# Constant matmuls in two waits of TensorE, and expert tiles finished in pairs

### What does this kernel compute?

```python
mod = (silu(c) @ wmod).reshape(8, 6, 1, 128)          # sa, ca, ga, sb, cb, gb
h = layernorm(x) * (1 + ca) + sa                      # x: 8 x 1024 x 128, float32
lifted  = tanh(relu(h @ Wl1 + bl1) @ Wl2 + bl2)
x_trans = relu(concat(h, lifted) @ Wf1 + bf1) @ Wf2 + bf2
Bm, Cm = x_trans @ W2 + b2, x_trans @ W3 + b3         # 16 wide
delta = softplus(x_trans @ W1 + b1)
dA = exp(-celu(delta[..., None] * A))                 # 128 x 16 for each token
h_new = dA * state + x_trans[..., None] * delta[..., None] * Bm[..., None, :]
x = x + ga * einsum('bln,bldn->bld', Cm, h_new)
h = layernorm(x) * (1 + cb) + sb
idx, gates = argmax and largest softmax of (h @ Wr + br)   # 8 experts
x = x + gb * gates * (gelu(h @ W1[idx] + b1[idx]) @ W2[idx] + b2[idx])
```

### What does the change do?

Three matmuls of the identity with 256 columns of constants, into a PSUM bank whose content is done with, are put at slot 8.03, ahead of the third replication batch, and four at slot 9.2, ahead of the ranks. They wait until VectorE has taken what was in that bank. In the second stage the weights and biases of an expert lie in one row, copied by one instruction into a ring of 6 and fetched one turn earlier; the two products of a pair of tiles go to one of three banks, and bias, gate and residual are applied to the pair by three instructions in place of six. The loop over tiles begins two tiles later and has as many rounds as before.

```diff
-    reps=(1.31, 3.18, 8.04, 10.76), summed=(17.44, 17.72, 17.73, 17.74), turn=-34.04, ...
+    warm=(8.03, 9.2), reps=(1.31, 3.18, 8.04, 10.76), summed=(17.44, 17.72, 17.73, 17.74), turn=-34.04, ...
...
+                def warm(times):
+
+                    e.wait_ge(tanh_arg, min(c.n + 3, NCH) if c.static() else c.n + 3)
+                    for _ in range(times):
+                        e.matmul(ps_0[:, 0:2 * P], ident, consts[:, C_SEL:C_SEL + 2 * P], start=True, stop=True)
...
+                    warm=[lambda: warm(3), lambda: warm(4)], turn=turn, z1=z1, ...
...
-        TILES = dict(total=NT, slots=TILE_SLOTS, ring=RING, loop_from=6, rounds=(NT - 9) // RING,
+        TILES = dict(total=NT, slots=TILE_SLOTS, ring=RING, loop_from=8, rounds=(NT - 9) // RING,
...
-        y_banks = (ps_o, ps_x, ps_d[3], ps_d[2])
+        y_banks = (ps_o, ps_x, ps_d[3])
...
                 def second():
                     e.wait_ge(hid_ready, t.n + 1)
-                    e.wait_ge(w2s_ready, t.n + 1)
-                    if t.has(4):
-                        e.wait_ge(v_y, 2 * t.n - 7)
+                    if t.has(6):
+                        e.wait_ge(v_y, t.n - 5 - t.q % 2)
+                    at = t.q % 2 * D
...
                 def fetch():
                     x = expert_of(t)
-                    if t.has(4):
-                        e.wait_ge(v_y, 2 * t.n - 7)
-                    e.tensor_copy(w1s[:, t.q % 4, :], ffn1[:, bass.ds(x, 1), :].rearrange("p o f -> p (o f)"))\
-                        .then_inc(w1s_ready, 1)
-                    if t.has(4):
-                        e.wait_ge(y_psum, t.n - 3)
-                    e.tensor_copy(w2s[:, t.q % 4, :, :], ffn2[:, bass.ds(x, 1), :, :].rearrange("p o f d -> p (o f) d"))\
-                        .then_inc(w2s_ready, 1)
+                    if t.has(WRING):
+                        e.wait_ge(y_psum, t.n - 5)
+                        e.wait_ge(v_y, t.n - 5 - t.q % 2)
+                    e.tensor_copy(ws[:, t.q % WRING, :], ffn[:, bass.ds(x, 1), :].rearrange("p o f -> p (o f)"))\
+                        .then_inc(ws_ready, 1)
+
+                if t.q % 2 == 0:
+                    return [(-13, fetch)]
+                pair = slice(t.q - 1, t.q + 1)
...
-                    e.tensor_tensor(ys[:, t.q, :], ys[:, t.q, :], xs[:, t.q, D:2 * D], ALU.add).then_inc(y_ready, 1)
-
-                return [(-9, fetch), (6.8, finish_1), (7.4, finish_2), (8, finish_3)]
+                    e.tensor_tensor(ys[:, pair, :], ys[:, pair, :], xs[:, pair, D:2 * D], ALU.add)\
+                        .then_inc(y_ready, 2)
+
+                return [(-13, fetch), (6.8, finish_1), (7, finish_2), (7.2, finish_3)]
```

More of the change, by code:

```diff
@@ L48 @@
 SOFTPLUS_CLAMP = 30.0
-W1C = F + FC + D
+B1 = 2 * F
+B2 = B1 + FC
+WC = B2 + D
+WRING = 6
 C_ID = 0
@@ L91 @@
 TENSOR_SLOTS = dict(
-    reps=(1.31, 3.18, 8.04, 10.76), summed=(17.44, 17.72, 17.73, 17.74), turn=-34.04, z1=-29.77, z2=-24.33, z3=-21.18,
+    warm=(8.03, 9.2), reps=(1.31, 3.18, 8.04, 10.76), summed=(17.44, 17.72, 17.73, 17.74), turn=-34.04, z1=-29.77, z2=-24.33, z3=-21.18,
     z4=-19.28, z5=-15.09, zb=11.27, zc=-13.45, s=13.45, turn_h2=27.49, back_h2=29.16, logits=39.69, ranks=41.23,
@@ L207, in build @@
         br = sb("br", [P, E])
-        ffn1 = sb("ffn1", [P, E, W1C])
-        ffn2 = sb("ffn2", [P, E, FC, D])
+        ffn = sb("ffn", [P, E, WC])
         ct = sb("ct", [P, B])
@@ L270, in build @@
         tile_w = sb("tile_w", [P, 5, NT])
-        tile_expert = sb("tile_expert", [P, NT + 3], I32)
-        tile_start = sb("tile_start", [P, NT + 2], I32)
+        tile_expert = sb("tile_expert", [P, NT], I32)
+        tile_start = sb("tile_start", [P, NT], I32)
         room = u[:, :, :, :].rearrange("p k q c -> p (k q c)")
@@ L292, in build @@
         assert taken[0] <= NK * NQ * CH
-        w1s = x_in[:, :, :].rearrange("p c t -> p (c t)")[:, 0:4 * W1C].rearrange("p (q f) -> p q f", q=4)
-        w2s = x_in[:, :, :].rearrange("p c t -> p (c t)")[:, 4 * W1C:4 * (W1C + F)]\
-            .rearrange("p (q f d) -> p q f d", q=4, f=FC)
+        ws = x_in[:, :, :].rearrange("p c t -> p (c t)")[:, 0:WRING * WC].rearrange("p (q f) -> p q f", q=WRING)
+        assert WRING * WC <= NCH * J * D and RING % WRING == 0 and WRING % 2 == 0 and F == FC * D
         setup_room = row[:, :, :, :].rearrange("p q j r -> p (q j r)")
@@ L393, in build @@
         xst_ready = sem("xst_ready")
-        w1s_ready = sem("w1s_ready")
-        w2s_ready = sem("w2s_ready")
+        ws_ready = sem("ws_ready")
         hid_psum = sem("hid_psum")
@@ L417, in build, with y_bank @@
         N_W = 13
-        y_banks = (ps_o, ps_x, ps_d[3], ps_d[2])
+        y_banks = (ps_o, ps_x, ps_d[3])
+        def y_bank(t):
+            return y_banks[t.q // 2 % 3]
         def load_ring(e, table, at, limit):
@@ L475, in _ @@
             e.dma_start(x_in[:, 2:NCH, :], a["x"][2:NCH].rearrange("c p t -> p c t")).then_inc(x_here[2], 16)
[L476 to L479, removed]
+            e.dma_start(ffn[:, :, F:B1].rearrange("p e (f d) -> p e f d", f=FC), a["ffn_W2"]).then_inc(ffn_in, 16)
+            e.dma_start(ffn[:, :, 0:F], a["ffn_W1"]).then_inc(ffn_in, 16)
+            e.dma_start(ffn[:, :, B1:B2], a["ffn_b1"]).then_inc(ffn_in, 16)
+            e.dma_start(ffn[:, :, B2:WC], a["ffn_b2"].rearrange("(o e) d -> o e d", o=1)
                         .to_broadcast([P, E, D])).then_inc(ffn_in, 16)
@@ L489, in _ @@
             e.wait_ge(pad_sent, 16 * E)
-            before, start_of = picker(e, tile_start, 2, 4, E * REGION - P)
+            before, start_of = picker(e, tile_start, 0, 4, E * REGION - P)
             def tile_load(t):
@@ L639, in gelu @@
                     ins = e.activation(hid[:, t.q % 2, f, :], (ps_0, ps_1)[t.q % 2][:, f * P:(f + 1) * P], ACT.Gelu,
-                                       bias=w1s[:, t.q % 4, F + f:F + f + 1])
+                                       bias=ws[:, t.q % WRING, B1 + f:B1 + f + 1])
                 ins.then_inc(hid_ready, 1)
@@ L789, in chunk_steps @@
                     reps=[lambda k=k: reps(k) for k in range(NK)], summed=[lambda k=k: summed(k) for k in range(NK)],
-                    turn=turn, z1=z1, z2=z2, z3=z3, z4=z4, z5=z5, zb=zb, zc=zc, s=s, turn_h2=turn_h2, back_h2=back_h2, logits=logits,
+                    warm=[lambda: warm(3), lambda: warm(4)], turn=turn, z1=z1, z2=z2, z3=z3, z4=z4, z5=z5, zb=zb, zc=zc, s=s, turn_h2=turn_h2, back_h2=back_h2, logits=logits,
                     ranks=ranks, turn_o=turn_o)
@@ L804, in first @@
                     e.wait_ge(xst_ready, t.n + 1)
-                    e.wait_ge(w1s_ready, t.n + 1)
+                    e.wait_ge(ws_ready, t.n + 1)
                     if t.has(2):
@@ L809, in first @@
                         ins = e.matmul((ps_0, ps_1)[t.q % 2][:, f * P:(f + 1) * P],
-                                       w1s[:, t.q % 4, f * P:(f + 1) * P], xst[:, t.q % 2, :], start=True, stop=True)
+                                       ws[:, t.q % WRING, f * P:(f + 1) * P], xst[:, t.q % 2, :], start=True, stop=True)
                     ins.then_inc(hid_psum, 1)
@@ L814, in second @@
                     e.wait_ge(hid_ready, t.n + 1)
-                    e.wait_ge(w2s_ready, t.n + 1)
-                    if t.has(4):
-                        e.wait_ge(v_y, 2 * t.n - 7)
+                    if t.has(6):
+                        e.wait_ge(v_y, t.n - 5 - t.q % 2)
+                    at = t.q % 2 * D
                     for f in range(FC):
-                        ins = e.matmul(y_banks[t.q % 4][:, 0:D], hid[:, t.q % 2, f, :], w2s[:, t.q % 4, f, :],
+                        ins = e.matmul(y_bank(t)[:, at:at + D], hid[:, t.q % 2, f, :],
+                                       ws[:, t.q % WRING, F + f * D:F + (f + 1) * D],
                                        start=(f == 0), stop=(f == FC - 1))
@@ L1168, in _ @@
                                         in1=tile_w[:, 2, :], op0=ALU.mult, op1=ALU.add))
-            e.scalar_tensor_tensor(out=tile_start[:, 2:], in0=tile_w[:, 3, :], scalar=total[:, 0:1],
+            e.scalar_tensor_tensor(out=tile_start[:, :], in0=tile_w[:, 3, :], scalar=total[:, 0:1],
                                    in1=tile_w[:, 4, :], op0=ALU.add, op1=ALU.mult)
-            e.tensor_copy(tile_expert[:, 3:], tile_w[:, 1, :]).then_inc(table_ready, 1)
+            e.tensor_copy(tile_expert[:, :], tile_w[:, 1, :]).then_inc(table_ready, 1)
             e.wait_ge(table_ready, 1)
             e.wait_ge(ffn_in, 64)
-            before, expert_of = picker(e, tile_expert, 3, 3, E - 1)
+            before, expert_of = picker(e, tile_expert, 0, 4, E - 1)
             def tile_steps(t):
@@ L1192, in finish_1 @@
                     if t.has(RING):
+                        e.wait_ge(stored[t.q - 1], 16 * t.round)
                         e.wait_ge(stored[t.q], 16 * t.round)
-                    e.tensor_tensor(ys[:, t.q, :], y_banks[t.q % 4][:, 0:D], w1s[:, t.q % 4, F + FC:W1C], ALU.add)\
```

(14 more changed lines are left out.)

### Where does the old version spend its time?

How to read it: one execution, slowest core, us unless ns; L and a number is a source line. 1 busy time by engine, 2 the same in 40 slices (tenths; PEclk the granted TensorE clock), 3 DMA queues, 4 the chain that set the end, 5 groups by cost and what they waited for, 6 DMA issues and landing times.

```text
span 730.8 us, 12506 instructions
## 1 busy us (share of the span) xinstructions
PE 546.3 (75%) x3252; PEld 309.9 (42%) x3252; DVE 523.8 (72%) x1555; ACT 500.7 (69%) x997; POOL 447.8 (61%) x268
## 2 busy tenths in 40 slices
PE   1766567596796886976978879766463699999993
PEld 1422122233233333433333333322223698999993
DVE  2454697978787878688778787777846466786683
ACT  1235777888888889789789798884620566666662
POOL 0001666577968778679688687686844155665563
PEclk9766797797887978978879779786665799999997
DMA  8910000000100101101001011010012454534440
GB/s 264 360 39 1 0 0 1 0 35 10 44 13 32 43 0 43 43 0 43 22 22 43 0 43 43 1 44 12 33 44 76 127 140 125 143 107 139 116 122 3
DMA packets 25310, 43.48 MB, mean 59 GB/s; under 512 B 5677, under 2 KB 17712, under 8 KB 25153
## 3 DMA queue, kind: packets, MB, share of 16 engines
q1 hardware_dynamic: 18880, 26.32, 12.3%
q0 software_dynamic: 6400, 16.82, 6.4%
HBM read 24.74 MB, written 18.91 MB: 60 GB/s over the span
## 4 chain that ended last, share of the span: by engine, by line
PE 54%; DVE 17%; ACT 13%; issue 10%; DMA 2%; POOL 2%; SPq 1%; DVEq 1%; ACTq 0%; POOLq 0%
PE ps_d L728 9%; PE ps L809 8%; DVE u L991 8%; PE ps_o L736 5%; ACT u L579 5%; PE ps L693 4%; PE ps_d L819 3%; PE ps L694 3%; PE ps_o L712 3%; PE ps L679 2%; ACT u L586 2%; PE ps L698 2%; PE ps_o L819 2%; PE ps_x L819 2%; PE ps L702 2%
## 5 line engine op out<-in xcount | busy, mean ns | idle before, releaser
L1220 POOL TENSOR_TENSOR u<-u,crep 128x1024 f32<-128x1024 f32 x128 | 299.4, 2361 | 174.6 <-ACT u L586 174.3
L991 DVE SCALAR_TENSOR_TENSOR u<-ps_d,a_pos,u 128x512 f32<-128x512 f32 x256 | 181.3, 742 | 29.7 <-ACT u L579 29.2
L579 ACT ACTIVATE u<-ps_d,a_neg 128x512 f32<-128x512 f32 x256 | 161.9, 691 | 14.5 <-PE ps_d L728 11.2
L728 PE MATMUL ps_d<-delta,consts 32*128 32x512 f32 x512 | 99.0, 852 | 71.1 <-DVE u L991 71.1
L586 ACT ACTIVATE u<-u 128x1024 f32<-128x1024 f32 x128 | 133.7, 1058 | 20.0 <-DVE u L991 20.0
L1240 POOL DMA_INDIRECT out_dram<-u x72 | 84.6, 1175 | 72.5 <-DVE u L1204 45.9
L639 ACT ACTIVATE u<-ps,x_in 128x128 f32<-128x128 f32 x288 | 82.2, 368 | 50.2 <-PE ps L809 47.6
L809 PE MATMUL ps<-u,x_in 128*128 128x128 f32 x576 | 77.6, 278 | 7.8 <-issue 6.5
L1231 POOL DMA_INDIRECT rows<-row,slot x64 | 63.6, 994 | 27.8 <-issue 16.5
L809 PEld LDWEIGHTS ps<-u,x_in 128*128 128x128 f32 x576 | 71.3, 195 | 8.9 <-issue 7.3
L728 PEld LDWEIGHTS ps_d<-delta,consts 32*128 32x128 f32 x512 | 25.8, 237 | 105.0 <-DVE u L991 96.0
(11 more groups left out here) (168 smaller groups left out, 948.3 us busy)
## 6 DMA issues: line engine op xcount, KB each, us to landing
u<-rows SPq DMA_DIRECT2D x72, 192.5 KB, 2.5
ffn<-ffn_W_dram SPq DMA_DIRECT2D x2, 2048.0 KB, 20.3
x_in<-x_dram SPq DMA_DIRECT2D x1, 3584.0 KB, 15.1
rows<-pad SPq DMA_DIRECT2D x8, 192.5 KB, 4.8
out_dram<-u POOLq DMA_INDIRECT x72, 2.8
rows<-row,slot POOLq DMA_INDIRECT x64, 2.8
consts<-consts_dram SPq DMA_DIRECT2D x1, 760.0 KB, 4.9
x_in<-x_dram SPq DMA_DIRECT2D x2, 256.0 KB, 4.3
```

The costliest lines, as they stand in the source:

```text
L579: e.activation(u[:, k, qd, :], ps_d[i % NQ][:, :], ACT.Exp, scale=a_neg[:, NK * qd + k:NK * qd + k + 1]).then_inc(e_ready, 1)
L728: e.matmul(ps_d[qd][:, :], sel[rows_of, k, :], delta[rows_of, c.q, :], start=True, stop=True).then_inc(rep_ready, 1)
L991: e.scalar_tensor_tensor(out=u[:, k, qd, :], in0=ps_d[i % NQ][:, :], scalar=a_pos[:, g:g + 1], in1=u[:, k, qd, :], op0=ALU.mult, op1=ALU.a ...
L1220: e.tensor_tensor(u[:, k, q0:q1, :], u[:, k, q0:q1, :], crep[:, c.q, :].unsqueeze(1).broadcast_to([P, q1 - q0, CH]), ALU.mult)\
```

### How fast was the old version?

| | |
|---|---|
| median of three runs | 730.86 us (729.38 to 731.84) |
| profiled execution, its own time | 732.61 us |
| its span | 730.8 us |
| TensorE matmul busy | 546.3 us (75%) |
| VectorE busy | 523.8 us (72%) |
| ScalarE busy | 500.7 us (69%) |
| GpSimd busy | 447.8 us (61%) |
| mean granted TensorE clock | 0.826 |
| replication batches, L728, 512 matmul records | 99.0 us busy, 71.1 us idle before, ended by VectorE's L991 |
| ranks, L776 | 31.3 us idle before, ended by VectorE's L1083 |
| copies of weights, L1182 and L1186, 72 each | 496 and 421 ns each |
| one scatter of a tile, L1240 | 1175 ns on GpSimd |

### What was predicted before the run?

TensorE was taken to bound part of each first-stage chunk, then ScalarE. 730.9 us less 18 for the first stage plus 1.5 for the tail gave about 714 us, 8 times in 10 between 702 and 727.

### Did it help?

New time over old: 0.9592, so faster.

After the change the kernel takes 699.61 us (median of four, 698.93 to 701.89) against 730.12 us; the ratio is 0.9592 (0.9569 to 0.9615).

The account below looks back on a forecast made before the run.

Parts of the forecast that it names:

- the constant matmuls fit the two waits, keep the clock up and return 0.95 us on the fourth batch and about as much on the pair behind it: First stage: three (1.3 us) and four (1.7 us) fit waits of 2.42 and 2.13 us; 1.9 us a chunk returned.
- The strongest way to the other side: First stage: clock falls anyway, four constant matmuls take 3.4 us, delay 1.3 us a chunk; about 750 us; slower had chance 0.07.
- about 60% of it comes through, 1.15 us a chunk and 18 us in all: First stage, 16 chunks: of 1.9 us a chunk about 60% shortens the kernel, as ScalarE and VectorE are busy.
- The 1.9 us that I took the share of: First stage: about 0.95 us each from the fourth replication batch and L693 if the clock holds, 1.9 us a chunk.
- the expert stage gains nothing: Expert stage: TensorE busy 46.6 of 50 us at full clock, VectorE 37.4, so the changes there gain nothing.
- longer instructions buy nothing: Expert stage: fewer and longer copies and sums on VectorE give no gain.
- the tail grows by 1.5 us: Kernel's end: last two stores leave together, one scatter (1.18 us) later; wider sums add perhaps 0.3 us; 1.5 us in all.

### Why the gain was nearly twice the forecast

**The main cause of the outcome** is TensorE's clock in the first stage. Before the change TensorE waited 2.42 us before the third replication batch and 1.7 to 2.1 us before the ranks of each chunk, with little between, and came out of this at the lower of its two levels, a granted clock of 0.50 (1.2 GHz): the fourth replication batch took 2.09 us instead of 1.14, the matmul pair behind it 1.98 instead of 1.02. With the constant matmuls alone, and the expert stage of before, the kernel took 707.87 us against 731.42: 24 of some 30.5 us. The other 6.6 us are the expert stage's, whose changes alone gave 724.92 us.

**That the constant matmuls fit the two waits, keep the clock up and return 0.95 us on the fourth batch and about as much on the pair behind it: right in size, not in every step.** They were priced at 1.3 and 1.7 us and show 1.56 and 1.99 us; the batch went from 2.09 to 1.14 us in 14 of 16 chunks, the pair from 1.98 to 1.10. But the clock still falls in the wait before the third batch in about every other chunk, where the three constants take up to 2.85 us instead of 1.56; they bring it back more than they keep it up. That both waits have to be filled, as I took for granted, was wrong: with the four ahead of the ranks alone the kernel took 699.99 us, as fast as with both, and with the three ahead of the third batch alone 735.55 us, slower than before. The wait ahead of the ranks stands just before TensorE's chain of 16 us; what comes out of it slow is on the path. The strongest way to the other side, that the four run at the lower clock, push the ranks back and so cost time, came half true with the four alone: they took 3.78 us, and the kernel still took 699.99 us.

**That about 60% of it comes through, 1.15 us a chunk and 18 us in all: the step that failed first.** From the first chunk's fourth batch to the last one's it was 440.4 us and became 416.6 us: 23.8 us, 1.6 us a chunk, and in the middle chunks 1.8, as periods of 28.02 and 29.96 us in turn became 26.51 and 27.86. I had inferred from the busy shares of ScalarE and VectorE, 23.9 and 21.9 of 27 us, that they would soon set the pace. But in the two periods from 260.96 us before the change ScalarE waited 5.8 us for TensorE and VectorE 6.9 us, and in the two from 274.70 us after it 2.7 us each: much of their free time was waiting for TensorE. The chain of waits passes within a chunk from TensorE (260.96 to 276.92 us) to ScalarE, to VectorE and back to TensorE (288.98 us), so a delay in one link moves the whole ring. At 26.51 us all of the traced steps of TensorE run at full speed, and what a period is longer by is close to the time lost at the lower clock in it: before, 1.5 us in the shorter one, where L679 also starts 1.5 us later after the fourth batch than in the period of 26.51 us (14.82 against 13.32 us).

The 1.9 us that I took the share of came from one chunk, and the two waits that I set ahead of its fourth batch stand behind it. Ahead of that batch, at 260.96 us, the third batch too took 2.09 us (255.11 us) and the wait for the ranks was 1.72 us. The loss alternated: some 1.9 us in the shorter period, and some 3.8 us in the longer one, where the third batch and the second pair behind the fourth (L694) were slow as well; that is 2.8 us a chunk. After the change some 1.6 us are still lost in every other period, in the three constants and the third batch. So about 2 us a chunk were recovered, and nine tenths of that came through, as an estimate from these durations; that the 1.8 us lie so near the 1.9 us is chance.

The trace shows the two levels side by side: the same eight records take 2.09 us at a granted clock of 0.50 and 1.14 us at 1.00, and before the change the third batch took the one and the other in turn. On this the Trainium skill ("TensorE: Matmul & The Clock Gate", Part 1) says that the clock is gated to either 1.2 or 2.4 GHz by how busy TensorE has been, and in "A second HAM failure mode: psum-queue depth-cycling" that short idle times between groups of matmuls can make it swing, with the cost paid between the bursts. The trace agrees on the levels and the swing; the cost stands here at the head of the burst, in the batch and the pair behind it. A rule from a wait's length alone does not come out of these runs: behind a wait of 1.72 us ahead of the ranks the second pair took 1.02 us before the change, and with the three constants alone 1.91 us.

**That the expert stage gains nothing, as TensorE is busy 46.6 of 50 us there and VectorE only 37.4: wrong.** The missing 3.4 us were on the chain. VectorE stands for 4.24 us at the end of each round of 12 tiles and has otherwise no pause: a tile took it 1.70 us, and 12 x 1.70 + 4.24 = 24.6 us is the round that TensorE showed too (616.53 to 641.14 us), whose own work is 22.75 us, the round after the change. TensorE's waits of 1.3 to 1.8 us at the loop's ends stood in the chain of waits as five gaps of 0.98 to 1.44 us under "issue", and I had passed them over. After the change TensorE's stretch in this stage is 8.0 us shorter (572.94 to 720.13 before, 546.15 to 685.35 after). The step that I had not priced is the fetch one turn earlier: with the fetch at its old slot, all else as changed, TensorE waits 2.2 to 3.5 us at the loop's ends and the kernel takes 720.86 us. That longer instructions buy nothing held for the pairs: finished singly, the tiles gave 697.5 us. Whether the single copy is needed beside the earlier fetch wasn't tried; by the 24.6 us of a round with two copies I'd expect so, as an estimate.

**That the tail grows by 1.5 us: right.** From TensorE's last matmul to the end it is 10.7 us before (720.13 to 730.8) and 12.4 us after (685.35 to 697.8). With the tiles finished singly it is 10.7 us again (680.7 to 691.4), so it is the pairs that lengthen it.

### What carries over to other kernels?

When the same instruction shows two durations, sum up what the slow ones cost on the chain, and look for the wait just ahead of them; fill that one with matmuls of constants, and try each such filling alone, since one in the wrong place can cost time: here some 11 us. A busy share says little about what an engine can still give: an engine at 75% that stands in one block at each end of a loop can set the pace, and short gaps that return once a loop in the chain of waits are worth adding up. Where a loop's end holds up an engine that feeds another, fetch further ahead: here one tile earlier was enough to take away waits of 1.3 to 1.8 us.

### What I had not expected of the hardware

- Four constant matmuls ahead of the ranks that ran wholly at the lower clock (3.78 us) and held up the ranks behind them cost no more in the end than those that ran at full speed: 699.99 against 699.61 us.
- Constant matmuls in one wait made the clock come back later behind the next: with the three ahead of the third batch alone, the second pair behind the fourth batch took 1.9 us in three chunks of four, where without any constant matmuls the same work took that only in every other chunk. Why is not shown.
- VectorE stands for 3.8 to 4.4 us at the end of a round of the loop over tiles, before the change and after it, while TensorE, with a loop of its own, shows no gap there once its weights are ready. VectorE loads twelve expert numbers into registers there; how the time divides between that and the loop's branch no run shows.
